# Attention scores from half of the array's rows: heads split over the partition halves, and the halves alternating between the two passes

## The chip, the cores and the metric

The kernel runs on one core of a Trainium2 chip. The metric is the time of the device in microseconds (us), the median of several executions. Engines are named as in the profile: PE is TensorE, PEld its weight loads, DVE VectorE, ACT ScalarE, POOL GpSimd and SP SyncE, which here only issues transfers.

## The reference

Eight batches of 512 tokens with 128 features go through two layers. Each layer normalizes, runs attention with 16 heads of 8 features, and a mixture of 8 experts beside it, and gates the one with the other.

```
# layer 0: causal attention with rotary positions, one expert per token
scores = einsum('bhqd,bhkd->bhqk', rope(Q), rope(K)) * 8**-0.5   ; scores = -inf above the diagonal
out    = einsum('bhqk,bhkd->bhqd', softmax(scores), V) @ wo.T
# layer 1: attention without a mask, keys serve as values, two experts per token and a shared one
attn = softmax(einsum('bhnd,bhmd->bhnm', q, k) * 128**-0.5) ; out = einsum('bhnm,bhmd->bhnd', attn, k)
```

## The kernel before

Each layer is the same sequence: projections of all eight batches, the routing of tokens to experts, attention of batches 0 to 3, the experts, attention of batches 4 to 7. Attention goes by **groups** of 4 heads, 4 groups to a batch, 16 groups to each half of a layer, 64 in all.

Queries and keys have 8 features, but are kept as sums of bf16 parts, so that a score is a product over 48 rows (`KS`); the second pass adds two rows that subtract the row's maximum (`KM` = 50). `Qs` and `Ks` hold them in partitions 0 to 49, one head of 512 tokens behind the other along the free axis; partitions 50 to 127 hold zeros, and every score matmul is given all 128 rows.

A group is seen twice by PE.

- The **first pass** (`first_pass`, L781 in layer 0, L787 in layer 1) makes scores with queries on the partitions, in PSUM banks 2 to 5. DVE takes the maxima of their rows (`row_max`, L1156 and L1162) and frees the banks by the semaphore `s_used`. There are 16 tiles of 128 queries in a group. Layer 0 has one maximum for each, over four banks in rotation, of 128, 256, 384 or 512 keys; layer 1 takes two tiles with one reduction, over two pairs of banks.
- The maxima are turned by PE (`m_T`, L794), split in two bf16 parts by ACT (`m_hi`, L602) and DVE (`m_lo`, L1168) and written into rows 48 and 49 of `Qs` by two transfers of SP (`maxima`, L309).
- The **second pass** goes by steps (`STEPS`): a matmul with keys on the partitions and 512 or fewer queries along the free axis (L856) into bank 0 or 1, in layer 0 with a second one of 128 columns that adds the causal mask (L861, identity times mask). ACT takes the exponential of the bank (L636). A step waits for the exponential of the step two before it (`exp_done`). Layer 0 has 11 steps a group: four heads at key tile 0, four at key tile 1, two and two at tile 2, all four at tile 3. Layer 1 has 16.
- `weighted_v` (L818) multiplies the exponentials by the values, once for each key tile; its four heads stand in four column strips of 32. `o_T` (L805) turns the finished output, which ACT has copied (`o_copy`, L607), and DVE normalizes it.

PE's instructions are in one order written out by hand (`attention` in the tensor block): in each step the second pass of group g, then a share of the first pass of group g+2, then at fixed steps (`SUMS`, `M_TURN`, `O_TURN`) a weighted sum, `m_T` or `o_T`. In layer 1 the weighted sums come behind steps 2, 6, 10 and 14, and the two tiles of one reduction are both made at an odd step. The two middle batches of each half are a loop with registers (`Fori`) on every engine, the others are written out.

POOL carries the values to their slots (`v_slot`, L470), which `weighted_v` waits for, and between them scatters tokens to the experts (L459) in the first half of a layer and gathers their results (L494) in the second.

## Time and profile before

| | us |
|---|---|
| median of 3 executions | 1272.39 (1271.06 to 1274.04) |
| span of the profiled execution, first to last instruction | 1268.8 |
| median less that span | 3.6 |
| PE matmul busy | 1135.5 (89%) |
| DVE busy | 866.3 (68%) |
| ACT busy | 682.7 (54%) |
| mean granted clock of TensorE | 0.956 |

The profiled execution's own time is its span; the profile has none for what lies around it, and 3.6 us is what separates it from the median. Matmuls overlap in the pipeline and their ends are modelled, so the distance between the starts of two matmuls says more than their durations. By stage: attention of layer 0 stands at 118 to 275 and 375 to 549 us, that of layer 1 at 682 to 890 and 1045 to 1263 us; the experts lie between the halves, and the projections ahead of the first one of each layer.

### The profile page before, as it was taken

How to read it: one execution, taken by the hardware profiler on the slowest of the kernel's cores; microseconds unless marked ns; L12 is line 12 of the kernel's file. 1: busy time of each engine (PE TensorE's matmuls, PEld its weight loads, DVE VectorE, ACT ScalarE, POOL GpSimd, SP SyncE). 2: the span in 40 equal slices, each digit the busy share in tenths (PEclk: the TensorE clock that was granted, in tenths of full speed). 3: DMA queues.
4: the chain of work that ended last, by engine and by line, in shares of the span. 5: the costliest groups of instructions: out<-in, count | busy, mean ns of one | idle time of the engine just before them, and what ended most of it. 6: DMA issues, size and time to landing. Idle time of an engine off the chain costs nothing. (4 is left out here: it accounts for less than half of the span.)

```text
span 1268.8 us, 25378 instructions
## 1 busy us (share of the span) xinstructions
PE 1135.5 (89%) x7376; PEld 602.9 (48%) x7376; DVE 866.3 (68%) x2027; ACT 682.7 (54%) x1217; POOL 353.6 (28%) x386
## 2 busy tenths in 40 slices
PE   4756999989999999679978999999999999989976
PEld 2432444449974444447642323232888882223221
DVE  7888788855557888243388878787544448767863
ACT  1331666642236666635534777777322237757785
POOL 6775500000017310132227730000000007776100
PEclk9886999999999999889987999999999999989998
DMA  9485321147854211514372221113688863321102
GB/s 281 162 253 153 85 44 39 40 106 195 220 149 101 51 39 28 155 37 167 136 187 66 79 65 27 39 27 85 178 213 216 215 184 77 89 51 35 27 13 66
DMA packets 125013, 138.94 MB, mean 110 GB/s; under 512 B 15747, under 2 KB 96131, under 8 KB 124933
## 3 DMA queue, kind: packets, MB, share of 16 engines
q1 hardware_dynamic: 118788, 125.37, 36.8%
q0 software_dynamic: 6144, 12.60, 3.8%
q8 instruction: 39, 0.64, 0.2%
q14 instruction: 42, 0.34, 0.1%
HBM read 81.28 MB, written 49.82 MB: 103 GB/s over the span
## 5 line engine op out<-in xcount | busy, mean ns | idle before, releaser
L636 ACT ACTIVATE PT<-ps 128x512 f32<-128x512 f32 (+1 forms) x864 | 482.0, 578 | 222.7 <-PE ps L861 99.4
L1162 DVE TENSOR_REDUCE mx<-ps 128x2 f32<-128x1024 f32 x256 | 306.3, 1219 | 83.3 <-PE ps L787 78.9
L856 PE MATMUL ps<-Qs,Ks 128*128 128x512 bf16 (+3 forms) x1024 | 336.1, 347 | 24.8 <-ACT PT L636 15.8
L1156 DVE CUSTOM_DVE_ANT_0 dump<-ps,cst 128x128 bf16<-128x128 f32 (+3 forms) x512 | 228.7, 485 | 54.1 <-PE ps L781 51.0
L856 PEld LDWEIGHTS ps<-Qs,Ks 128*128 128x128 bf16 x1024 | 98.1, 97 | 320.8 <-ACT PT L636 284.5
L818 PE MATMUL ps<-PT,Vs 128*32 128x512 f32 (+3 forms) x2048 | 233.4, 528 | 6.6 <-issue 5.5
L470 POOL COPY Vs<-v_sb 128x128 f32<-128x128 f32 (+1 forms) x64 | 18.6, 296 | 644.0 <-PE ps L818 315.7
L787 PE MATMUL ps<-Ks,Qs 128*128 128x512 bf16 x512 | 159.2, 395 | 6.2 <-DVE xn_sb L1041 3.6
L666 ACT ACTIVATE PT<-PT 128x1024 f32<-128x1024 f32 x62 | 65.6, 1058 | 182.1 <-DVE PT L1244 182.1
L1244 DVE TENSOR_TENSOR PT<-ps,we 128x1024 f32<-128x1024 f32 x62 | 75.9, 1225 | 98.9 <-PE ps L922 98.9
L781 PE MATMUL ps<-Ks,Qs 128*128 128x128 bf16 (+3 forms) x512 | 131.1, 310 | 8.8 <-DVE mx L1156 7.6
L932 PE MATMUL ps<-we,PT 128*128 128x128 f32 x992 | 123.3, 277 | 4.0 <-ACT PT L666 2.2
L932 PEld LDWEIGHTS ps<-we,PT 128*128 128x128 f32 x992 | 119.7, 193 | 13.1 <-issue 7.7
L922 PE MATMUL ps<-xeT,we 128*128 128x256 f32 x496 | 121.5, 388 | 1.9 <-DVE xeT L1239 1.8
L459 POOL DMA_INDIRECT xs_d<-xs_sb,pos x96 | 92.8, 966 | 28.2 <-issue 27.8
L861 PE MATMUL ps<-maskb,idbf 128*128 128x128 bf16 x512 | 98.6, 220 | 0.0
L922 PEld LDWEIGHTS ps<-xeT,we 128*128 128x128 f32 x496 | 90.3, 192 | 14.9 <-DVE xeT L1239 2.0
L818 PEld LDWEIGHTS ps<-PT,Vs 128*32 128x32 f32 x2048 | 41.3, 108 | 68.7 <-issue 52.1
L787 PEld LDWEIGHTS ps<-Ks,Qs 128*128 128x128 bf16 x512 | 49.0, 99 | 44.0 <-DVE mx L1162 13.2
L494 POOL DMA_INDIRECT yg_sb<-ys_d,pos x64 | 60.8, 950 | 18.7 <-issue 18.7
L781 PEld LDWEIGHTS ps<-Ks,Qs 128*128 128x128 bf16 x512 | 44.5, 99 | 39.3 <-DVE mx L1156 15.5
L861 PEld LDWEIGHTS ps<-maskb,idbf 128*128 128x128 bf16 x512 | 50.5, 99 | 6.7 <-issue 0.3
(158 smaller groups left out, 1094.4 us busy)
## 6 DMA issues: line engine op xcount, KB each, us to landing
we<-in_e_dram SPq DMA_DIRECT2D x62, 320.0 KB, 3.7
Qs<-qk_d SPq DMA_DIRECT2D x64, 192.0 KB
Ks<-qk_d SPq DMA_DIRECT2D x64, 192.0 KB
we<-in_e_dram SPq DMA_DIRECT2D x39, 258.0 KB, 2.9
xe<-xs_d SPq DMA_DIRECT2D x62, 128.0 KB, 3.3
ys_d<-ye SPq DMA_DIRECT2D x62, 128.0 KB, 3.5
xs_d<-zero SPq DMA_DIRECT2D x14, 512.0 KB, 6.0
qk_d<-part SPq DMA_DIRECT2D x16, 384.0 KB, 2.9
```

The costliest lines, as they stand in the source:

```text
L459: pool.indirect_dma_start(xs_d[L], bass.IndirectOffsetOnAxis(ap=pos[:, n:n + 1], axis=0), xs_sb[:, n % NT, :], None).then_inc(s["scattered ...
L636: act.activation(PT[:, kt % 2, hs[0]:hs[-1] + 1, q0:], src, ACT.Exp, scale=SCALE[L]).then_inc(s["exp_done"], 1)
L781: mm = pe.matmul(ps[:, 2 + n % 4, 0:(qt + 1) * P], Qs[:, g, h, qt * P:(qt + 1) * P], Ks[:, g, h, 0:(qt + 1) * P], start=True, stop=True)
L787: mm = pe.matmul(ps[:, 2 + qt, :], Qs[:, g, n // 2, qt * P:(qt + 1) * P], Ks[:, g, n // 2, :], start=True, stop=True)
L818: mm = pe.matmul(ps[h * VW:(h + 1) * VW, 6, q0:], Vs[:, g, kt, h, :], PT[:, kt % 2, h, q0:], start=(kt == 0), stop=(kt == TB - 1), skip_gr ...
L856: mm = pe.matmul(ps[:, bank, c0:c0 + 512 - q0], Ks[:, g, h, kt * P:(kt + 1) * P], Qs[:, g, h, q0:], start=True, stop=(L == 1), skip_group_ ...
L861: mm = pe.matmul(ps[:, bank, c0:c0 + P], idbf[:, :], maskb[:, :], start=False, stop=True, skip_group_check=True)
L922: mm = pe.matmul(ps[:, 2 + 2 * par + c // 2, c % 2 * U:(c % 2 + 1) * U], we[:, par, W_1 + c * P:W_1 + (c + 1) * P], xeT[:, par, :], start= ...
L932: mm = pe.matmul(ps[:, 6 + par, n * P:(n + 1) * P], hT[:, par, c, n * P:(n + 1) * P], we[:, par, W_2 + c * P:W_2 + (c + 1) * P], start=(c ...
L1156: dve.tensor_tensor_reduce(dump[:, P * qt * (qt + 1) // 2:P * (qt + 1) * (qt + 2) // 2], ps[:, 2 + n % 4, 0:N], cst[:, C_MASK + 512 - N:C_ ...
L1162: dve.tensor_reduce(mx[:, g, n // 2, qt:qt + 2], ps[:, 2 + qt:4 + qt, :], AX.X, ALU.max).then_inc(s["s_used"], 1)
L1244: dve.tensor_tensor(hb[:, par], ps[:, 2 + 2 * par:4 + 2 * par, :].rearrange("p a (c t) -> p (a c) t", c=2), we[:, par, W_B1:W_B1 + FC].uns ...
```

## The change

Every score matmul reads 48 or 50 rows in place of 128, in one of two tiles of 64 rows. Heads 0 and 1 of a group lie in partitions 0 to 49, heads 2 and 3 in partitions 64 to 113; `Qs` and `Ks` are half as long. With it go:

- the order of heads: steps of the second pass take heads 0, 2, 1, 3, and the first pass takes 2, 0, 3, 1, by query tiles in the outer order, so that a first-pass matmul mostly lies in the other half than the second-pass matmul of its step;
- in layer 0 the step of all four heads at key tile 3 becomes two of two heads (12 steps, one exponential more), and the causal mask, which must also stay within 64 rows, becomes two matmuls of 64 and 128 columns instead of one of 128;
- in layer 1 each step has one first-pass matmul, where each odd step had two; the wait for the maxima stands before the first tile of a pair;
- PE's loop over the middle batches is written out; those of the other engines stay;
- four transfers in place of two for `Qs` and `Ks` of a group and for its maxima, and none for the zero rows; one `memset` of `Ks` on POOL replaces one of `Qs` there and two of `Ks` on DVE; the constants grow by 320 columns.

```diff
-STEPS = ([(kt, [h]) for kt in (0, 1) for h in range(4)] + [(2, [0, 1]), (2, [2, 3]), (3, [0, 1, 2, 3])],
-         [(kt, [h]) for kt in range(4) for h in range(4)])
+HEADS = (0, 2, 1, 3)
+STEPS = ([(kt, [h]) for kt in (0, 1) for h in HEADS] + [(kt, hs) for kt in (2, 3) for hs in ([0, 1], [2, 3])],
+         [(kt, [h]) for kt in range(4) for h in HEADS])
...
+def half_rows(h, k):
+    return slice(64 * (h // 2), 64 * (h // 2) + k)
+def first_item(n):
+    return n // G, (2, 0, 3, 1)[n % G]
...
-                        src = qk_d[L][i, bb, :, g * G:(g + 1) * G, :].rearrange("o r h t -> (o r) h t")
-                        sp.dma_start(dstk[0:KS, g, :, :], src).then_inc(s[f"ld{g}"], 16)
-                    sp.dma_start(Qs[KS:KM, g, :, :], zq_d).then_inc(s[f"ld{g}"], 16)
+                        for h in (0, 2):
+                            src = qk_d[L][i, bb, :, g * G + h:g * G + h + 2, :].rearrange("o r h t -> (o r) h t")
+                            sp.dma_start(dstk[half_rows(h, KS), g, :, :], src).then_inc(s[f"ld{g}"], 16)
...
-                        dst = Qs[r:r + 1, g, :, :].rearrange("o h (q t) -> o (h q) t", t=P)
-                        sp.dma_start(dst, m[:, g, :]).then_inc(s[f"min{g}"], 16)
+                        for k in (0, 1):
+                            dst = Qs[64 * k + r:64 * k + r + 1, g, :, :].rearrange("o h (q t) -> o (h q) t", t=P)
+                            sp.dma_start(dst, m[2 * TB * k:2 * TB * (k + 1), g, :]).then_inc(s[f"min{g}"], 16)
...
-                    chain(pool.memset(Qs[:, :, :, :].rearrange("p g h t -> p (g h t)").bitcast(F32), 0.0))
+                    pool.memset(Ks[:, :, :, :].rearrange("p g h t -> p (g h t)").bitcast(F32), neg1).then_inc(s_setup, 1)
...
+                    qt, h = first_item(n)
+                    keys = (qt + 1) * P if L == 0 else TB * P
                     if L == 0:
                         wait(pe, s["s_used"], n_items * (4 * b + g) + n - 3)
-                        h, qt = n // TB, n % TB
-                        mm = pe.matmul(ps[:, 2 + n % 4, 0:(qt + 1) * P], Qs[:, g, h, qt * P:(qt + 1) * P],
-                                       Ks[:, g, h, 0:(qt + 1) * P], start=True, stop=True)
-                    else:
-                        wait(pe, s["s_used"], n_items * (4 * b + g) + n - 1)
-                        for qt in (n % 2 * 2, n % 2 * 2 + 1):
-                            mm = pe.matmul(ps[:, 2 + qt, :], Qs[:, g, n // 2, qt * P:(qt + 1) * P],
-                                           Ks[:, g, n // 2, :], start=True, stop=True)
-                    mm.then_inc(s["s_ready"], 1)
+                    elif n % 2 == 0:
+                        wait(pe, s["s_used"], n_items * (4 * b + g) + n // 2 - 1)
+                    bank = 2 + n % 4 if L == 0 else 2 + n // 2 % 2 * 2 + h // 2
+                    r = half_rows(h, KS)
+                    mm = pe.matmul(ps[:, bank, 0:keys], Qs[r, g, h % 2, qt * P:(qt + 1) * P], Ks[r, g, h % 2, 0:keys],
+                                   start=True, stop=True)
+                    if L == 0 or n % 2 == 1:
+                        mm.then_inc(s["s_ready"], 1)
...
-                                                   Ks[:, g, h, kt * P:(kt + 1) * P], Qs[:, g, h, q0:],
+                                                   Ks[r, g, h % 2, kt * P:(kt + 1) * P], Qs[r, g, h % 2, q0:],
...
-                                        mm = pe.matmul(ps[:, bank, c0:c0 + P], idbf[:, :], maskb[:, :],
+                                        pe.matmul(ps[:, bank, c0:c0 + 64], mk[r64, M_EA:M_EA + P], mk[r64, M_A:M_A + 64],
+                                                  start=False, stop=False, skip_group_check=True)
+                                        mm = pe.matmul(ps[:, bank, c0:c0 + P], mk[r64, M_EB:M_EB + P], mk[r64, M_B:M_B + P],
...
-                                    for n in range(i * n_items // n_steps, (i + 1) * n_items // n_steps):
+                                    for n in range(i * 16 // n_steps, (i + 1) * 16 // n_steps):
                                         first_pass(b + (g + 2) // NG, (g + 2) % NG, n)
...
-                    with pe.Fori(b0 + 1, b0 + HALF - 1) as b:
+                    for b in range(b0 + 1, b0 + HALF - 1):
...
-                            chain(dve.memset(Ks[64:P].rearrange("p g h t -> p (g h t)").bitcast(F32), 0.0))
...
-                    chain(dve.memset(Ks[0:64].rearrange("p g h t -> p (g h t)").bitcast(F32), neg1))
```

## Rows read from the trace of the kernel before

**Rows 1.** The page: busy time of each engine (share, instructions).

```profile
PE 1135.5 (89%) x7376; PEld 602.9 (48%) x7376; DVE 866.3 (68%) x2027; ACT 682.7 (54%) x1217; POOL 353.6 (28%) x386
```

**Rows 2.** The page's costliest groups: busy, mean ns of one, idle before, releaser.

```profile
L636 ACT ACTIVATE PT<-ps 128x512 f32<-128x512 f32 (+1 forms) x864 | 482.0, 578 | 222.7 <-PE ps L861 99.4
L1162 DVE TENSOR_REDUCE mx<-ps 128x2 f32<-128x1024 f32 x256 | 306.3, 1219 | 83.3 <-PE ps L787 78.9
```

**Rows 3.** Windows: length, then busy PE, PEld, DVE, ACT, POOL, granted clock, DMA.

```profile
118.00:264.00 146.00, 141.88 (x1270) 68.53 (x1268) 118.19 (x531) 94.46 (x195) 26.29 (x37) 0.99 0.22 51
662.00:682.00 20.00, 15.86 (x34) 2.80 (x35) 17.97 (x18) 1.54 (x2) 15.43 (x16) 0.52 0.15 50
683.00:884.00 201.00, 197.62 (x1090) 60.57 (x1088) 160.83 (x174) 153.56 (x286) 49.81 (x62) 1.00 0.21 52
1244.00:1260.00 16.00, 13.11 (x73) 2.92 (x65) 5.70 (x10) 12.25 (x24) 0.00 (x0) 1.00 0.22 66
```

**Rows 4.** Chain of waits, layer 1: one weighted sum in four.

```profile
1073.61 0.99 PE ps L818 x8
...
1086.21 1.00 PE ps L818 x8
...
1098.89 1.00 PE ps L818 x8
...
1111.64 1.00 PE ps L818 x8
```

**Rows 5.** Timeline of four steps of layer 1: start, duration, engine, line.

```profile
1090.40 0.39 PE L856 MATMUL ps<-Qs,Ks 128*128 128x512 bf16 x1
...
1090.63 0.59 PE L787 MATMUL ps<-Ks,Qs 128*128 128x512 bf16 x2
...
1090.83 2.32 ACT L636 ACTIVATE PT<-ps 128x512 f32<-128x512 f32 x4 [0.72 <-PE ps L856]
...
1091.26 2.35 DVE L1162 TENSOR_REDUCE mx<-ps 128x2 f32<-128x1024 f32 x2 [0.25 <-PE ps L787]
...
1091.48 0.10 PEld L856 LDWEIGHTS ps<-Qs,Ks 128*128 128x128 bf16 x1 [0.53 <-ACT PT L636]
...
1092.45 1.06 PE L818 MATMUL ps<-PT,Vs 128*32 128x512 f32 x8
...
1093.45 0.39 PE L856 MATMUL ps<-Qs,Ks 128*128 128x512 bf16 x1
```

**Rows 6.** Timeline of ACT in the four steps with the output's copy.

```profile
1084.03 0.59 ACT L607 COPY xT<-ps 128x512 f32<-128x512 f32 x1 [0.43 <-PE ps L818]
```

**Rows 7.** Timeline of PE in layer 1's last group, which has no first pass.

```profile
1244.72 0.60 PE L856 MATMUL ps<-Qs,Ks 128*128 128x512 bf16 x2
1245.80 0.88 PE L856 MATMUL ps<-Qs,Ks 128*128 128x512 bf16 x2 [0.47 <-ACT PT L636]
...
1247.60 0.60 PE L856 MATMUL ps<-Qs,Ks 128*128 128x512 bf16 x2
```

**Rows 8.** Timeline of POOL and PE where the gathers of layer 1 end.

```profile
1129.52 0.29 POOL L470 COPY Vs<-v_sb 128x128 f32 x1 [2.01 <-DMA xs_sb<-ys_d,pos]
...
1129.87 0.23 PEld L818 LDWEIGHTS ps<-PT,Vs 128*32 128x32 f32 x8 [5.81 <-issue]
```

**Rows 9.** Timeline of PE in a group of layer 0.

```profile
147.20 0.39 PE L856 MATMUL ps<-Qs,Ks 128*128 128x512 bf16 x1
...
148.04 0.39 PE L856 MATMUL ps<-Qs,Ks 128*128 128x512 bf16 x1 [0.29 <-ACT PT L636]
...
151.36 1.06 PE L818 MATMUL ps<-PT,Vs 128*32 128x512 f32 x8
...
156.94 0.39 PE L856 MATMUL ps<-Qs,Ks 128*128 128x512 bf16 x1
```

**Rows 10.** Timeline of SP in the same group.

```profile
151.26 0.51 SPq L309 DMA_DIRECT2D Qs<-mhi  x1
```

**Rows 11.** Timeline of DVE in the first projections.

```profile
26.68 3.47 DVE L1047 MEMSET Ks<- 64x4096 f32 x1 [0.91 <-issue]
```

More of the change, by code:

```diff
@@ L59 @@
 C_DESC, C_JU, C_J, C_NHALF, C_MASKT = 896, 904, 920, 960, 992
-NCONST = 992 + 128
+M_EA, M_EB, M_A, M_B, NMASK = 0, 128, 256, 320, 448
+NCONST = 992 + NMASK
 UE = NT * P // U
@@ L169, in build @@
         lg = sb("lg", [P, NT, E])
-        Qs = sb("Qs", [P, NG, G, TB * P], BF16)
-        Ks = sb("Ks", [P, NG, G, TB * P], BF16)
+        Qs = sb("Qs", [P, NG, 2, TB * P], BF16)
+        Ks = sb("Ks", [P, NG, 2, TB * P], BF16)
         PT = sb("PT", [P, 2, G, TB * P])
@@ L600, in m_hi @@
                     act.wait_ge(s["mT_ready"], NB * NG * L + 4 * b + g + 1)
-                    wait(act, s[f"min{g}"], BASE[L] + 32 * b)
+                    wait(act, s[f"min{g}"], BASE[L] + 64 * b)
                     act.copy(mhi[:, g, :], ps[0:G * TB, 7, 0:P]).then_inc(s["mh_ready"], 1)
@@ L902, in _ @@
                 for g in (0, 1):
-                    for n in range(n_items):
+                    for n in range(G * TB):
                         first_pass(0, g, n)
@@ L993, in _ @@
                     chain(dve.tensor_copy(oneb[:, :], cst[:, C_ONE:C_ONE + P]))
-                    chain(dve.tensor_copy(idbf[:, :], idb))
-                    chain(dve.tensor_copy(maskb[:, :], cst[:, C_MASKT:C_MASKT + P]))
+                    chain(dve.tensor_copy(mk[:, :], cst[:, C_MASKT:C_MASKT + NMASK]))
                 def norm(b, par):
@@ L1166, in m_lo @@
                     dve.wait_ge(s["mh_ready"], NB * NG * L + 4 * b + g + 1)
-                    wait(dve, s[f"min{g}"], BASE[L] + 32 * b)
+                    wait(dve, s[f"min{g}"], BASE[L] + 64 * b)
                     dve.tensor_tensor(mlo[:, g, :], ps[0:G * TB, 7, 0:P], mhi[:, g, :], ALU.subtract
@@ L1336, in layout @@
     const[:, C_MASK + 384:C_MASK + 512] = np.where(r[None, :] > r[:, None], -BIG, 0)
-    const[:, C_MASKT:C_MASKT + P] = np.where(r[:, None] > r[None, :], -BIG, 0)
+    low = r % 64
+    const[:, C_MASKT + M_EA:C_MASKT + M_EA + P] = low[:, None] == r[None, :]
+    const[:, C_MASKT + M_EB:C_MASKT + M_EB + P] = low[:, None] + 64 == r[None, :]
+    const[:, C_MASKT + M_A:C_MASKT + M_A + 64] = np.where(low[:, None] > r[None, :64], -BIG, 0)
+    const[:, C_MASKT + M_B:C_MASKT + M_B + P] = np.where(low[:, None] + 64 > r[None, :], -BIG, 0)
     const[:, C_DESC:C_DESC + E] = E - np.arange(E)
```

28 lines of the change are left out of this document (12 added, 16 removed).

## The prediction, made before the changed kernel was run

> **What bounds the kernel now.** First the page. PE is busy 89% of the span, DVE 68%, ACT 54% [rows 1], which invites the thought that a smaller load on PE comes back in full. The windows correct it: in attention of layer 1 PE is busy 98%, but ACT and DVE are at 76% and 80% of the same stretch [rows 3], so at most a fifth is to be had before another engine is full. The chain of waits and the timeline then show what sets the pace.
>
> In layer 1 a group takes 12.60 us where the batches are written out and 12.75 where they are a loop [rows 4]. The timeline of four steps [rows 5], counted from the second-pass matmul behind a weighted sum: first-pass pair at 0.23, exponential from 0.43, third step at 1.08, weighted sum at 2.05, next second-pass matmul at 3.05. The reader is to see that the third step did not wait for PE's own work: its weights stood idle for ACT. It comes 0.05 behind the end of the first exponential (0.43 + 0.60), with two banks in rotation. Only behind it does PE's work set the pace (0.97 to the weighted sum, 1.00 for the sum). A group is two such blocks of 3.05 and two that hold `m_T` or `o_T`, (12.60 - 6.10) / 2 = 3.25 on average.
>
> The best row for the change is the last group, which has no first pass at all [rows 7]: steps at 0, 1.08 and, by the 0.88 of two matmuls of which one takes 0.39, 1.57; next block at 2.88. **That is the floor: if the first pass cost PE nothing, a block of 3.05 would be 2.88.** Four first-pass matmuls are 0.88 of PE's time; 0.71 of it lies in waits for ACT and would be idle instead.
>
> **Part by part, layer 1.** I take it that two matmuls in different halves run side by side. The trace has none in row tiles; its nearest rows are the weighted sums, 8 matmuls of 512 columns in four column strips of 32, behind which PE goes on after 1.00 [rows 5]. One behind another they would take 8 x 0.22 = 1.76 at the least, by the 0.22 of a bf16 matmul of 512 columns (of the two in 0.59 each lasts 0.38, so they start 0.21 to 0.22 apart). So strips do run side by side. The two bounds for what a first-pass matmul adds are 0 and 0.22. I take 0, nearest to the strips. The Trainium skill (TensorE: Matmul & The Clock Gate, Part 3) says that tiles in different row groups start about 4 ns apart; the sum by it is the one below, and no row of this trace shows it for rows.
>
> The order is second pass half A, first pass B, second pass B, first pass A. So pairs form. But each reduction's pair is now made one tile per step, and the wait for the banks has moved forward: the tile at the fourth step needs the reduction that started at this block's first step. That is 0.43 + 1.22 for the reduction [rows 2] + 0.05 = 1.70, later than the exponential's 1.57. From there 1.31 to the next block, as in rows 7 (2.88 - 1.57). **A block is 3.01.** One in four has the copy of the output (0.59) ahead of its first exponential [rows 6]; that exponential starts at 0.62 instead of 0.43, and the block is 3.20. `o_T` (four transposes) and `m_T` fall into the idle stretch from 0.44 to 1.08 and cost nothing; without that cover 0.44 and 0.11. A group: 3 x 3.01 + 3.20 = 12.23, gain 0.37. PE's written-out loop removes the 0.15 between the two periods of rows 4 where it applied, which I put down to the register instructions of PE's queue: gain 0.52 (0.37 if they are ACT's or DVE's, 2 us in the sum).
>
> Sum for the first half, 8 groups of each: 3.0 + 4.1 = 7.1. In the second half nothing counts before 1129.5: POOL is still gathering, and PE waits 5.8 us for the values of the seventh group [rows 8]; a faster PE waits longer. Left are 5.6 groups that were in the loop and 2 written out (the last two have no first pass): 2.9 + 0.7 = 3.6. Layer 1: **-10.7**.
>
> **Layer 0.** In time of matmuls the halves overlap less, because a step is now three matmuls in one half (scores, mask of 64, mask of 128), and PE issues in order: the first-pass matmul can start only behind the last of them, and the next step lies in its own half. Walking the issue order of a group in columns of 2.4 GHz, second pass 5,120, masks 3,072, first pass 5,120; of these 13,312 the overlap leaves 9,728, against 12,288 before: 1.07 us less if 64 columns cost half of 128, 0.64 if as much. What takes it back: (a) the third step waits for ACT, 0.85 behind the second [rows 9], as before; (b) up to the first weighted sum (4.16 us [rows 9]) three further waits for exponentials and for the output's copy stay, and I get 3.95; (c) the first pass now goes by query tile, so the narrow tiles come first, and between the weighted sums of key tiles 0 and 1 stand 1,664 columns where there were 1,280, and one more exponential of 256 columns and one more round of PE and ACT follow. My walk ends at 9.65 to 9.9 against 9.74 [rows 9]. I take +0.05 for each of the 30 groups with a first pass, and 0.5 for the masks of the last groups: **+2**. The bounds are -0.4 and +0.3 a group, -12 and +9.
>
> **The rest.** SP: two more transfers of the maxima, about 0.5 each. In layer 0 the first leaves at 151.26 [rows 10], the last at about 152.8, and rows 48 and 49 are waited for at the next group's step 0, one step before 156.94 [rows 9]: hidden, and about 1 late if that cover went. The loads come a group ahead. The second `memset` of DVE, 3.47 and 0.91 idle before it [rows 11], goes; but POOL's chain of reciprocal roots and rotations paces these stages, and 320 more columns of constants land ahead of it. I take 0, between 0 and -4. PE's code is longer, but straight; the written-out batches run no slower than the looped ones [rows 4].
>
> Total: -10.7 + 2 = -8.7. The profiled execution's 1268.8 would become 1260.1; the same 3.6 outside makes **1263.7**, against a median of 1272.4.
>
> **The skill against the change.** The trace has ACT and DVE at 76% and 80% [rows 3] and ACT's latency on the path. The Trainium skill (TensorEngine Tiling (Array Packing), PSUM Bottleneck) says that tiling speeds up TensorE but not what empties PSUM. By it the gain is the floor's, not the columns'; rows 7 agree (2.88, not 2.2).
>
> **Rivals.**
>
> 1. *More comes back*: the reduction is ready in time, blocks reach 2.88 (0.13 x 4 x 23.6 groups = 12 less), or layer 0 reaches its lower bound (12 less). One of the two gives about 1252. Speaks for it: rows 7. Against: the wait worked out above.
> 2. *A wash*: the halves run side by side, but a new round through ACT and the masks cost 0.3 in layer 0 (+9): 1271. Speaks for it: waits for ACT already split that group.
> 3. *The halves do not overlap* (other side). Then the spread first pass hurts: first-pass tile at 0.23, reduction ready at 0.23 + 0.42 + 1.22 + 0.05 = 1.92, block 1.92 + 1.31 = 3.23, 0.18 worse for three blocks in four. Layer 1: 16 x 0.55 - 8 x 0.15 = 7.6 in the first half, 7.6 x 0.55 - 5.6 x 0.15 = 3.3 in the second (before 1129.5 the 5.8 of slack takes it). Layer 0: mask 16 x 0.03 to 0.06 and nothing hidden, +0.5 x 30 = 15. **1298**. It decides from about 9 us of its 26 on, that is once less than two thirds of a first-pass matmul are hidden. Speaks against: the strips.
> 4. *Every change of half drains the array.* Going into and out of a weighted sum costs 0.09 (0.31 where a 512-column matmul needs 0.22). Paid at all 32 changes of a layer-1 group it is a block of 3.5, +1.8 a group, and as much in layer 0: about 1360. Speaks against: the strips start together. The Trainium skill (TensorEngine Tiling (Array Packing), Key Properties) has a drain for a change of mode, not of tile, which would leave it out.
> 5. *The clock falls* to its lower level in attention, since PE is less busy. In the prologue, with first passes only, it is granted 0.52 [rows 3]; At half the clock PE's own work is twice as long; with the pairs a group of 12 becomes one of some 16, in 64 groups: about 1500. Against: the last group, as sparse as the pairs would be, holds 1.00 [rows 3].
>
> **How the numbers follow.** Forecast 0.50 (own range 1257 to 1269), rival 1 0.10, rival 2 0.14, rival 3 0.18, rival 4 0.05, rival 5 0.03. Faster by over 0.2% (2.5 us, about what a measurement here can tell from none) holds the first two, 0.60, and a little of the second rival: 0.62; same 0.12; slower 0.26. The range goes from rival 1 (1250) to rival 3 (1299) and leaves out about a tenth.
>
> **What would show it.** First and second-pass matmuls of layer 1 starting within some ns of each other; blocks of 3.01, with the tile of the fourth step behind a wait for DVE, not ACT; groups of 12.2 with no difference between batches; a longer wait for POOL at the seventh group of the second half, which still ends about 84 us behind that half's start; groups of 9.7 in layer 0. I am wrong if starts stay 0.22 apart, if L856 idles for DVE in layer 0, or if the clock row shows less than 1.00 there.

## The result, and the profile of the changed kernel

The changed kernel takes 1299.78 us (median of 4 executions, 1290.7 to 1305.58) against 1273.22 for the kernel before on the same chip: a ratio of 1.0222, 95% interval 1.0187 to 1.0257. It is **slower by 2.2%**, where 1263.7, 0.7% faster, was forecast. The profiled execution has a span of 1288.8 us and lies at the low end of the range, so the traces show 20.0 of the median's 26.6 us. The four executions stand in the order of their mean granted clock: 1290.70 at 0.934, 1295.48 at 0.932, 1304.07 at 0.922 and 1305.58 at 0.919.

First the page of the changed kernel: PE's busy time, the granted clock by slices of a fortieth of the span, and the two costliest groups (those of [rows 1] and [rows 2]).

```profile
PE 1086.9 (84%) x7887; PEld 560.5 (43%) x7888; DVE 855.3 (66%) x2024; ACT 672.2 (52%) x1249; POOL 351.5 (27%) x386
...
PEclk9785999999999999789995899999999999989987
...
L642 ACT ACTIVATE PT<-ps 128x512 f32<-128x512 f32 (+1 forms) x896 | 470.9, 565 | 247.1 <-PE ps L871 104.8
...
L1166 DVE TENSOR_REDUCE mx<-ps 128x2 f32<-128x1024 f32 x256 | 303.9, 1219 | 80.3 <-PE ps L793 77.2
```

PE is busy for 49 us less, and the kernel is slower. No engine is busy for longer. So look at how the work was laid out, and then at the clock. The layout first, in the timeline of a block of layer 1 in the changed kernel (the answer to [rows 5]); L864 is the second pass, L793 the first.

```profile
1098.98 0.39 PE L864 MATMUL ps<-Qs,Ks 50*128 50x512 bf16 x1
1098.98 0.60 PE L793 MATMUL ps<-Ks,Qs 48*128 48x512 bf16 x2
...
1099.44 2.36 DVE L1166 TENSOR_REDUCE mx<-ps 128x2 f32<-128x1024 f32 x2 [0.21 <-PE ps L793]
...
1100.05 0.39 PE L864 MATMUL ps<-Qs,Ks 50*128 50x512 bf16 x1 [0.47 <-ACT PT L642]
1100.06 0.39 PE L793 MATMUL ps<-Ks,Qs 48*128 48x512 bf16 x1
1100.54 0.39 PE L864 MATMUL ps<-Qs,Ks 50*128 50x512 bf16 x1
1100.72 0.39 PE L793 MATMUL ps<-Ks,Qs 48*128 48x512 bf16 x1
1101.04 1.06 PE L825 MATMUL ps<-PT,Vs 128*32 128x512 f32 x8
1102.03 0.39 PE L864 MATMUL ps<-Qs,Ks 50*128 50x512 bf16 x1
```

The pairs start within 0.01 us of each other: the halves do run side by side. The tile of the fourth step stands 0.18 behind its partner: it needs the banks of this block's first reduction, which ends at 1100.66 (1099.44 + 1.22), 0.06 ahead of it. The block is 3.05. Every weighted sum of key tile 0 in the chain of waits (the answer to [rows 4]) is 12.37 behind the last:

```profile
1073.31 0.99 PE ps L825 x8
...
1085.68 0.99 PE ps L825 x8
...
1098.05 0.99 PE ps L825 x8
...
1110.42 1.00 PE ps L825 x8
```

In layer 0 the halves overlap in a way that the prediction had left out. This is one step there (L869 and L871 are the two mask matmuls):

```profile
200.90 0.39 PE L864 MATMUL ps<-Qs,Ks 50*128 50x512 bf16 x1
200.91 0.23 PE L793 MATMUL ps<-Ks,Qs 48*128 48x128 bf16 x1
201.12 0.19 PE L869 MATMUL ps<-mk 64*128 64x64 bf16 x1
201.15 0.21 PE L871 MATMUL ps<-mk 64*128 64x128 bf16 x1
```

In the program the first-pass tile stands behind both masks of its step. Here it starts 0.01 behind the score matmul, 0.21 ahead of the first mask: it lies in the other half, and did not wait for the masks in front of it.

Now the windows (the columns are those of [rows 3]; the third from the end is the granted clock). The first fence is the kernel before in attention of layer 0, up to the group with the gates, the second the changed kernel.

```profile
119.00:265.00 146.00, 141.58 (x1270) 68.32 (x1268) 117.68 (x529) 95.16 (x196) 25.33 (x36) 1.00 0.22 53
375.00:507.00 132.00, 128.24 (x1160) 61.84 (x1160) 106.49 (x479) 85.80 (x178) 43.60 (x53) 1.00 0.24 55
```

```profile
119.00:265.00 146.00, 135.97 (x1427) 62.03 (x1427) 111.61 (x502) 90.49 (x198) 26.10 (x37) 0.94 0.17 51
163.50:166.90 3.40, 3.33 (x24) 1.10 (x21) 1.59 (x8) 1.47 (x4) 0.00 (x0) 0.50 0.01 2
391.00:523.00 132.00, 123.34 (x1308) 56.45 (x1308) 101.09 (x456) 82.38 (x182) 38.19 (x47) 0.96 0.18 51
682.30:700.00 17.70, 8.98 (x30) 1.50 (x30) 16.68 (x16) 1.54 (x2) 13.41 (x14) 0.50 0.17 53
700.00:716.00 16.00, 15.01 (x59) 2.46 (x58) 10.01 (x11) 8.55 (x17) 12.27 (x14) 0.50 0.17 54
717.00:902.00 185.00, 158.59 (x1031) 40.40 (x1031) 150.42 (x166) 138.39 (x269) 38.40 (x50) 1.00 0.17 51
1250.00:1262.00 12.00, 8.12 (x29) 1.91 (x29) 4.77 (x10) 9.21 (x15) 0.00 (x0) 0.50 0.17 44
```

The clock fell where it had held. In layer 0 it goes to the lower of its two levels (0.50, that is 1.2 of 2.4 GHz) in short single stretches like that at 163.5, in six of the 27 plain groups (all but the first and the last of each half and the one with the gates); one weighted sum shows it best, at 204.79, of eight matmuls of 512 columns that take 1.06 elsewhere:

```profile
204.79 1.94 PE L825 MATMUL ps<-PT,Vs 128*32 128x512 f32 x8
```

In layer 1 the low clock of the first passes ahead of the loop [rows 3] goes on through its first group, to 716. In the steady part (717 to 902) it is 1.00, with PE busy only 86%, while PE is busy 93% in those groups of layer 0 that hold no low stretch. So the clock is not lowest where PE idles most. Why the pairs hold the upper level in layer 1 and not in layer 0 is not shown.

By the starts of the exponentials that open each group, the 20.0 us between the two profiled executions divide like this (us; the last row but one ends where the last exponential starts):

| stretch | before | changed | difference |
|---|---|---|---|
| layer 0, first half, to its last group | 145.13 | 153.25 | +8.1 |
| layer 0, second half, to its last group but one | 134.94 | 141.44 | +6.5 |
| that group, with the gates | 21.74 | 24.70 | +3.0 |
| layer 1, first half: first group | 11.75 | 16.25 | +4.5 |
| the next 14 groups | 177.60 | 173.21 | -4.4 |
| its last group and the experts | 173.59 | 176.10 | +2.5 |
| second half, to the wait for POOL's gathers and past it (7 groups) | 95.10 | 93.74 | -1.4 |
| 7 more groups | 88.88 | 86.60 | -2.3 |
| the last two, with the gates | 30.50 | 33.73 | +3.2 |
| all else | | | +0.2 |

A group of layer 0 takes 9.87 (9.69 to 9.75 before), and 11.15 to 11.30 if a low stretch falls into it; the first takes 10.76 (9.16). The wait of [rows 8] is as it was, 84 us behind that half's start (1065.69):

```profile
1149.76 0.29 POOL L476 COPY Vs<-v_sb 128x128 f32 x1 [1.97 <-DMA xs_sb<-ys_d,pos]
```

```profile
1150.12 0.23 PEld L825 LDWEIGHTS ps<-PT,Vs 128*32 128x32 f32 x8 [5.94 <-issue]
```

The +2.5 at the experts I don't ascribe to the change: in the ten kernels below that kept their clock this stretch took 170.7 to 176.6, and 176.1 in run 2, whose groups are those of before. Its cause was not looked into. It has to be kept in mind below: differences of a few us between whole kernels can lie in such stretches, and the groups say more.

### The profile page after: what moved, and what is told of

Its sections match the earlier page's. It is cut to its first block and busy times, and to the rows that moved or that the text cites. A ratio compares the mean times of both kernels' runs of the same rounds, so it can differ in the third digit from the quotient of the medians.

```text
span 1288.8 us, 25972 instructions
## 1 busy us (share of the span) xinstructions
PE 1086.9 (84%) x7887; PEld 560.5 (43%) x7888; DVE 855.3 (66%) x2024; ACT 672.2 (52%) x1249; POOL 351.5 (27%) x386
## 3 DMA queue, kind: packets, MB, share of 16 engines
q0 software_dynamic: 6144, 12.60, 3.4%
## 5 line engine op out<-in xcount | busy, mean ns | idle before, releaser
L864 PE MATMUL ps<-Qs,Ks 50*128 50x512 bf16 (+3 forms) x1024 | 323.6, 357 | 80.0 <-ACT PT L642 67.3
L793 PE MATMUL ps<-Ks,Qs 48*128 48x512 bf16 (+3 forms) x1024 | 318.4, 362 | 19.9 <-DVE mx L1159 8.6
L1159 DVE CUSTOM_DVE_ANT_0 dump<-ps,cst 128x384 bf16<-128x384 f32 (+3 forms) x512 | 228.6, 485 | 70.9 <-PE ps L793 65.8
L825 PE MATMUL ps<-PT,Vs 128*32 128x512 f32 (+3 forms) x2048 | 247.0, 556 | 10.4 <-issue 5.7
L864 PEld LDWEIGHTS ps<-Qs,Ks 50*128 50x128 bf16 x1024 | 85.2, 94 | 390.0 <-ACT PT L642 307.9
L793 PEld LDWEIGHTS ps<-Ks,Qs 48*128 48x128 bf16 x1024 | 86.2, 94 | 42.9 <-DVE mx L1166 14.5
L871 PE MATMUL ps<-mk 64*128 64x128 bf16 x512 | 96.9, 219 | 0.0
L869 PE MATMUL ps<-mk 64*128 64x64 bf16 x512 | 88.9, 195 | 0.0
L871 PEld LDWEIGHTS ps<-mk 64*128 64x128 bf16 x512 | 48.0, 99 | 25.1 <-issue 2.8
L613 ACT COPY xT<-ps 128x512 f32<-128x512 f32 x64 | 37.3, 583 | 20.9 <-PE ps L825 20.9
```

The source lines that it names most:

```text
L793: mm = pe.matmul(ps[:, bank, 0:keys], Qs[r, g, h % 2, qt * P:(qt + 1) * P], Ks[r, g, h % 2, 0:keys], start=True, stop=True)
L825: mm = pe.matmul(ps[h * VW:(h + 1) * VW, 6, q0:], Vs[:, g, kt, h, :], PT[:, kt % 2, h, q0:], start=(kt == 0), stop=(kt == TB - 1), skip_gr ...
L864: mm = pe.matmul(ps[:, bank, c0:c0 + 512 - q0], Ks[r, g, h % 2, kt * P:(kt + 1) * P], Qs[r, g, h % 2, q0:], start=True, stop=(L == 1), ski ...
L869: pe.matmul(ps[:, bank, c0:c0 + 64], mk[r64, M_EA:M_EA + P], mk[r64, M_A:M_A + 64], start=False, stop=False, skip_group_check=True)
L871: mm = pe.matmul(ps[:, bank, c0:c0 + P], mk[r64, M_EB:M_EB + P], mk[r64, M_B:M_B + P], start=False, stop=True, skip_group_check=True)
L1159: dve.tensor_tensor_reduce(dump[:, n % 4, 0:N], ps[:, 2 + n % 4, 0:N], cst[:, C_MASK + 512 - N:C_MASK + 512], 1.0, -3.0e38, ALU.add, ALU.m ...
```

## The experiments

Two theories. **A**: the granted clock depends on how many of the array's rows the matmuls use; a score matmul of 48 or 50 rows is little work for it even where PE is busy. **B**: the clock fell because PE idles more, now that the pairs overlap, and the rows have no part in it.

**1. Rows alone.** The kernel before, its layout and order untouched, each score matmul reading 48 or 50 of its rows.

```diff
-   Qs[:, g, h, qt * P:(qt + 1) * P], Ks[:, g, h, 0:(qt + 1) * P]
+   Qs[0:KS, g, h, qt * P:(qt + 1) * P], Ks[0:KS, g, h, 0:(qt + 1) * P]
...
-   Ks[:, g, h, kt * P:(kt + 1) * P], Qs[:, g, h, q0:]
+   Ks[0:KM, g, h, kt * P:(kt + 1) * P], Qs[0:KM, g, h, q0:]
```

> The kernel before with one edit: score matmuls read rows 0 to 47 (first pass) and 0 to 49 (second pass), heads, order and layout as they were. Nothing can overlap, since all lie in the same half. Theory A (what PE loses in the clock comes from how few rows of the array are in use): groups keep 12.6 to 12.75 us in layer 1 and 9.7 in layer 0, but the clock falls in single stretches in layer 0 or stays low longer at the start of attention; 2 to 12 us slower. Theory B (the clock falls because PE idles between its matmuls): this kernel idles no more than before, so the clock rows stay as they were, within 1 us. Theory C (the loss in layer 0 is a drain at each change between a 64-row and a 128-row matmul): here the mask keeps 128 rows behind each score matmul of 50, so layer 0 would be far slower, some 1.5 us or more a group.

Measured: 1917.07 (1914.75 to 1918.85), 1.5077 of before (1.504 to 1.511). The page of this run, then its windows over attention of layers 0 and 1:

```profile
PE 1808.4 (94%) x7375; PEld 687.6 (36%) x7376; DVE 887.8 (46%) x2027; ACT 706.7 (37%) x1217; POOL 353.5 (18%) x386
...
PEclk9855555557975555568985555555599965555555
```

```profile
120.00:440.00 320.00, 320.00 (x1305) 92.21 (x1303) 128.12 (x543) 106.27 (x203) 24.60 (x36) 0.50 0.11 25
...
1016.00:1380.00 364.00, 364.00 (x1088) 80.70 (x1086) 165.99 (x174) 158.51 (x286) 49.77 (x62) 0.50 0.12 30
```

PE has no idle time at all in these windows, and the clock is 0.50 in both. The only edit is the number of rows, and `Qs` holds zeros in the rows left out (`Ks` does from row 64 on; its rows 50 to 63 hold -1), so that they add nothing to a score. B, by which rows have no part in it, is refuted, and A holds, at far more than the size expected (2 to 12 us). The Trainium skill (TensorE: Matmul & The Clock Gate, Part 1, What's actually happening) says that the gate is set by how busy PE has been; these windows differ from that, busy 320.00 of 320.00 at 0.50, so here the rows count too.

**2. PE's loop written out, alone.**

```diff
-                    with pe.Fori(b0 + 1, b0 + HALF - 1) as b:
+                    for b in range(b0 + 1, b0 + HALF - 1):
```

> The kernel before with only PE's loop over the middle batches written out. All theories: the 0.15 between looped and written-out groups of layer 1 goes if it is PE's registers: 8 groups in the first half and 5.6 in the second, 2.0 us faster (1271). If it is registers of ACT or DVE: 0. In layer 0 no change.

Measured: 1270.89 (1266.06 to 1274.18), 0.9994 (0.9981 to 1.0008). The middle groups of layer 1 stay at 12.75, so the 0.15 between the two periods of [rows 4] is not PE's.

**3. Work for the full array in layer 0.** The changed kernel and, in each group of layer 0, one matmul of 448 columns and 128 rows whose result nobody reads.

```diff
+                                if L == 0 and i == 1 and not last:
+                                    wait(pe, s["norm_done"], 4 * b + g - 1)
+                                    pe.matmul(ps[:, 7, 0:NMASK], mk[:, 0:P], mk[:, :], start=True, stop=True)
```

> The changed kernel with one more matmul in each group of layer 0: 448 columns over all 128 rows, into the bank of the transposes, behind step 1, where PE waits about 0.47 us for ACT; it serves only to keep the array in use. Theories A and B (the single stretches of low clock in layer 0 come from too little work of the array at the head of a group): they go, 6 stretches of about 1.4 us each, so 6 to 9 us faster than the changed kernel, and its executions agree better with each other; groups keep 9.87. If the low stretches have another cause: they stay, and the group is 9.9 to 10.1.

Measured: 1289.79 (1284.85 to 1300.04), 1.0132 of before (1.0088 to 1.0175), so 10 us less than the changed kernel by the medians, with 31 matmuls more. The ranges of the two overlap (1290.7 to 1305.58 there), and the traces are of the slowest execution here (1300.04) and of the fastest there, so the size is uncertain. Most groups of layer 0 are 9.86 to 9.89, and three low stretches lie inside them (groups of 11.41, 10.19 and 11.34) where there had been seven; the expectation had all of them go. Adding work did not make it slower, and probably made it faster, so time on PE was not what was missing. The run doesn't tell A from B: the added matmul uses all rows, and it also fills idle time (PE is busy 96% in a group, 93% before).

**4. Halves in layer 1 alone**, layer 0 as before (PE's loop written out).

```diff
+                                    r, hh = (slice(0, P), h) if L == 0 else (half_rows(h, KM), h % 2)
-                                                   Ks[:, g, h, kt * P:(kt + 1) * P], Qs[:, g, h, q0:],
+                                                   Ks[r, g, hh, kt * P:(kt + 1) * P], Qs[r, g, hh, q0:],
```

> The change in layer 1 alone: layer 0 as before (128 rows, 11 steps, one mask matmul, PE's loop written out), layer 1 in halves. If layer 0 holds the loss (its groups 9.87 against 9.74, and the clock): layer 0 takes what it took before, layer 1 gains 0.23 in 8 + 2 and 0.38 in 8 + 5.6 groups (7.4 us) less the slow start of its attention (4.5 us while the clock stays low): about 1270. If the clock costs as much in layer 1 as in layer 0: 1273 to 1280.

Measured: 1264.8 (1262.9 to 1270.09), 0.9955 (0.9937 to 0.9974): faster than before, and than the 1270 expected. Its windows ahead of layer 1's loop, in its first group, and at the end:

```profile
659.00:680.00 21.00, 10.09 (x34) 1.63 (x34) 19.24 (x21) 1.54 (x2) 15.39 (x19) 0.50 0.13 45
680.00:696.00 16.00, 15.01 (x59) 2.46 (x58) 10.01 (x11) 8.62 (x17) 12.47 (x14) 0.50 0.16 54
...
1225.00:1257.00 32.00, 22.64 (x94) 5.04 (x94) 9.12 (x17) 22.73 (x39) 0.00 (x0) 0.68 0.17 50
```

Layer 0 has its 9.68 and 9.74 again and no single low stretch inside a group. What is lost in layer 1 lies at its edges: first groups of 16.25 and 13.53, then 15.13 and 13.67 in the second half. These edges take back the whole gain: summed by groups as in the table, attention of layer 1 takes 1.0 more than before. The 3.1 by which the two traces differ lie outside it, 1.9 in layer 1's last group and experts and 1.3 in layer 0's; why is not shown.

**5. The changed kernel with 64 rows in the second pass**, the added rows of `Qs` zero. Attention has the same instructions, order and overlap; the setup has one `memset` more.

```diff
-                                    r, r64 = half_rows(h, KM), half_rows(h, 64)
+                                    r, r64 = half_rows(h, 64), half_rows(h, 64)
...
+                    pool.memset(Qs[:, :, :, :].rearrange("p g h t -> p (g h t)").bitcast(F32), 0.0).then_inc(s_setup, 1)
```

> The changed kernel, with one thing different: the second-pass score matmuls read 64 rows of each half instead of 50 (rows 50 to 63 of Qs are zero, so the scores are the same). No instruction is added to the attention, none is moved, and a matmul lasts as long. Theory A (the granted clock falls where TensorE uses too few rows of its array): some of the single low-clock stretches of 3.4 us inside layer 0's groups go, the groups stay at 9.87 without one, and the kernel is 3 to 10 us faster than the changed one: 1290 to 1297, 1.014 to 1.020 of before. Theory B (the clock falls because TensorE idles between pairs, rows have no part in it): idle time is the same, so the stretches and the time are too, 1299 to 1301, 1.022 of before.

Measured: 1283.58 (1282.8 to 1284.51), 1.0097 (1.0082 to 1.0111): **16 us less than the changed kernel for multiplying zeros**, more than A had said (3 to 10). The ranges do not overlap; the traces, with the changed kernel's fastest execution, show 6.1 of it. The same three stretches as above:

```profile
119.00:265.00 146.00, 135.99 (x1439) 62.01 (x1434) 112.36 (x506) 92.26 (x203) 25.90 (x37) 0.95 0.17 51
391.00:523.00 132.00, 118.52 (x1309) 55.05 (x1309) 100.67 (x447) 86.12 (x185) 36.95 (x46) 0.99 0.17 48
...
700.00:716.00 16.00, 13.47 (x74) 2.85 (x74) 11.95 (x13) 11.39 (x23) 12.04 (x14) 0.85 0.24 74
```

Most of what is low in the first of them is now its first group (12.87, with the clock low to 131.4); one single stretch is left there, at 233.7. Of the six low stretches in the plain groups of layer 0 one is left, and PE is busy for the same 93% of a plain group in both kernels. It is the cleanest form of the proof, since nothing in attention but the number of rows differs from the changed kernel.

**6. The order alone**: heads 0, 2, 1, 3, first pass by query tiles, 12 steps, every score matmul still at 128 rows with one mask matmul. Two things had to change with it: DVE writes what nobody reads of its maxima to another buffer, and waits for the projections before attention of layer 0, which so starts 4.1 later than before (122.81). So the total is not the price of the order; the groups are.

```diff
-                        mm = pe.matmul(ps[:, 2 + qt, :], Qs[:, g, n // 2, qt * P:(qt + 1) * P],
-                                           Ks[:, g, n // 2, :], start=True, stop=True)
+                        mm = pe.matmul(ps[:, 2 + n // 2 % 2 * 2 + h // 2, :], Qs[:, g, h, qt * P:(qt + 1) * P],
+                                       Ks[:, g, h, :], start=True, stop=True)
```

> The kernel before with the new order and nothing of the halves: heads 0, 2, 1, 3, first-pass tiles by query tile with the heads changing, 12 steps instead of 11 in layer 0, 16 tiles dealt over the steps in layer 1 with a maximum after each second one, TensorE's loop written out; every score matmul still reads 128 rows, one mask matmul of 128 columns for a head. It is what the changed kernel would be if halves neither overlapped nor lowered the clock. Rival 3 of the prediction priced it at 9.9 to 10.2 for a group of layer 0 and 12.9 to 13.1 for one of layer 1, 1285 to 1298 in all. Theory A: no low-clock stretch inside the groups of layer 0 (rows in use as before), layer 1 about 12.75 to 13.1, so the overlap was worth 0.4 to 0.7 in each of layer 1's 32 groups. Theory B (idle time lowers the clock): the 12-step layer 0 has more idle time than before, so single stretches come there as in the changed kernel. What would be new to both: groups of 12.4, the order and not the overlap having made layer 1 shorter.

Measured: 1288.3 (1286.42 to 1289.83), 1.0133 (1.0119 to 1.0148). Its windows over layer 0's first half and layer 1's, then its weighted sums in the chain of waits:

```profile
119.00:265.00 146.00, 136.99 (x1213) 68.14 (x1227) 118.66 (x529) 94.07 (x204) 24.72 (x36) 0.99 0.22 51
...
700.00:889.00 189.00, 183.23 (x970) 52.49 (x987) 145.58 (x157) 133.94 (x260) 41.35 (x53) 1.00 0.19 47
```

```profile
1091.17 0.99 PE ps L826 x8
...
1094.43 0.99 PE ps L826 x8
...
1097.67 1.00 PE ps L826 x8
```

Compare 119 to 265 with the changed kernel: PE is busy 136.99 here and 135.97 there, the clock 0.99 and 0.94, and no low stretch lies inside a group of this window. B would have led to some here too, unless 1% of idle time decides: PE is busy 94% of a plain group here and 93% there. Run 5, at the same 93%, closes that gap. And it prices the parts. Layer 1's blocks are 3.25 (rival 3 had 3.23) and its groups 13.17, so the overlap is worth 0.80 a group (0.4 to 0.7 expected) and the order costs 0.42 to 0.57 of it. Layer 0's groups are 9.84 and 9.90 against 9.87: there the halves, with the second mask matmul that they need, are worth **nothing**, and the order costs 0.15. Whether a gain and a cost cancel within that nothing is not shown.

**7. Layer 1 alone, with full-array work at its edges**: matmuls of 512 columns and 128 rows, results unread, between the first-pass tiles ahead of the loop, in the first group of either half, and while ACT computes the gates of either layer.

```diff
+                def keep(bank, count, g=0):
+                    for _ in range(count):
+                        pe.matmul(ps[:, bank, :], Ks[:, g, 0, 0:P], Ks[:, g, 0, :], start=True, stop=True)
...
+                        if L == 1 and n % 2 == 1:
+                            keep(6, 2, g)
...
+                                if L == 1 and first and i < 6:
+                                    keep(6, 1, g)
+                                if final and g == 2 and i == 2:
+                                    pe.wait_ge(s["s_used"], n_items * NG * NB)
+                                    keep(5 if L == 0 else 2, 22, g)
```

> Halves in layer 1 alone, as in the run before (1264.8, 0.9955 of before), and added to it matmuls of 512 columns and 128 rows whose results nobody reads, only where TensorE would stand idle or run few rows: two behind every second first-pass tile ahead of layer 1's loop (32), one in each of the first six steps of the first group of either half of layer 1, and 22 while the gates are computed on ScalarE, in the last batch of either layer. Theory A: the low-clock stretches at 659 to 700 and 1045 to 1062 go or shrink to 20 and 3 us, so that the first groups take 13 to 14 instead of 16.25, 13.53, 15.13 and 13.67, and the stretch at 1226 to 1240 does too: 5 to 12 us less, 1253 to 1260, 0.987 to 0.992 of before. The rival: the added matmuls only lengthen TensorE's work where they stand (some 60 of 0.22 to 0.43 us), the clock stays low for another reason (it is low after any idle stretch), and the time is 1265 to 1280.

Measured: 1262.52 (1257.85 to 1265.21), 0.9927 (0.991 to 0.9944), short of A's 1253 to 1260. The added matmuls are 88, not the 60 of the expectation, since the six stand in two groups and the 22 in two layers.

```profile
659.00:680.00 21.00, 18.34 (x71) 4.13 (x72) 19.53 (x18) 3.13 (x5) 15.95 (x19) 0.84 0.15 51
680.00:690.00 10.00, 8.77 (x56) 1.96 (x54) 7.80 (x9) 7.33 (x15) 7.56 (x9) 1.00 0.17 56
...
1216.00:1252.00 36.00, 31.48 (x124) 7.41 (x124) 9.12 (x17) 23.37 (x39) 0.00 (x0) 0.64 0.15 44
```

The start is repaired (first group 12.24 for 16.25), the end is not: behind the gates come two groups with no first pass and 50 rows in the second, and the clock is low from 1225.8 to the end. What the second half gained in its first groups went into its wait for POOL (20.50 at the seventh group, 15.59 in run 4).

**8. The kernel before with the same added matmuls** (the edit of run 7 on it, two behind each first-pass item ahead of layer 1's loop).

> The kernel before, with TensorE's loop written out (which alone gave 0.9994) and the same added matmuls in the same places as in the run with halves in layer 1. It shows what these matmuls are worth without halves. Theory A: before has little to win (its low stretches in layer 1 are 20 us around 663 to 683, 10 us at 1233 and 7 at 1127): 1264 to 1271, 0.994 to 1.000 of before, so that what the filled version with halves gains beyond this comes of the halves. If the added matmuls are as much worth here as there, the halves themselves have nothing to do with it; if this is slower than before by over 5 us, the added matmuls cost what they take.

Measured: 1267.23 (1264.61 to 1270.33), 0.9976 (0.9964 to 0.9989). So the added matmuls give 0.24% to the old kernel, and what run 7 has beyond that comes with the halves in layer 1. Not all of it is attention, though: there run 7's trace is only 0.3 shorter than before, since its low end takes back what its groups gained.

**9. Layer 1 alone, with 64 rows in the second pass**, nothing added.

```diff
-                                    r, hh = (slice(0, P), h) if L == 0 else (half_rows(h, KM), h % 2)
+                                    r, hh = (slice(0, P), h) if L == 0 else (half_rows(h, 64), h % 2)
```

> Halves in layer 1 alone, as in the run at 1264.8 (0.9955 of before), with its second-pass score matmuls reading 64 rows instead of 50 (the added rows of Qs are zero). No matmul is added. Theory A (rows in use): of the low-clock stretches of that run the ones in layer 1's attention shrink (659 to 700, 1045 to 1062, 1226 to 1252), the first groups take 13 to 15 instead of 16.25 and 15.13, and the time is 1257 to 1263, 0.988 to 0.993 of before. If rows mattered only in layer 0, where they gave 16 us: no change, 1264 to 1266. What the second half of layer 1 gains ahead of its seventh group may be lost in that group's wait for GpSimd's gathers, as seen in every run so far.

Measured: 1260.26 (1257.69 to 1262.84), 0.9926 (0.9901 to 0.995). One number in one line is worth as much as run 7's added matmuls (the intervals of runs 4 and 9 overlap, so the groups are the better evidence); the first group is 13.44 and the second 12.37, the second half's first 11.23. Attention of layer 1 takes 5.8 less than before in the trace, where it took 1.0 more in run 4.

**10. Both**: run 9 with the added matmuls of run 7.

> The same with 64 rows in the second pass, and the 60 added matmuls of the filled runs (32 among the first-pass tiles ahead of layer 1's loop, six in the first group of either half, 22 while the gates are computed, in either layer). Theory A: in the filled run at 1262.5 the clock went low again after the gates, at 1225.8, and stayed low for the last two groups, where no first pass runs and the second pass read 50 rows; with 64 rows it stays at 1.00 there, the last group takes 11 to 12 instead of 16, and the time is 1253 to 1258, 0.985 to 0.990 of before. If the low end of that run had another cause (the wait for the gates itself): 1261 to 1264 again.

Measured: **1257.71** (1256.23 to 1259.47), 0.9908 (0.9885 to 0.9931), the fastest of all kernels here. The same stretches again, the last up to the end of attention as in run 7:

```profile
658.00:680.00 22.00, 19.31 (x76) 4.41 (x77) 20.20 (x19) 4.11 (x8) 16.95 (x19) 0.85 0.16 54
680.00:692.00 12.00, 10.30 (x67) 2.38 (x66) 9.17 (x10) 8.79 (x17) 8.99 (x10) 1.00 0.25 80
...
1214.00:1245.00 31.00, 24.53 (x128) 7.01 (x130) 10.12 (x18) 25.08 (x42) 0.00 (x0) 0.94 0.17 52
```

The end now holds 0.94 where it had 0.64, by 14 more rows of zeros. The wait for the gates is still there, and the clock still falls behind it (1224.4 to 1227.8), but it comes back; in run 7 it stayed low. So the wait alone doesn't make the low end.

**11. ACT's and DVE's loops written out** in the kernel before, PE's left.

```diff
-                    with act.Fori(b0 + 1, b0 + HALF - 1) as b:
+                    for b in range(b0 + 1, b0 + HALF - 1):
...
-                    with dve.Fori(b0 + 1, b0 + HALF - 1) as b:
+                    for b in range(b0 + 1, b0 + HALF - 1):
```

> The kernel before with the loops of ScalarE and VectorE over the middle batches written out, TensorE's left as a loop (written out alone it changed nothing: 0.9994, looped groups of layer 1 still 12.75). If the 0.15 by which the looped groups of layer 1 are longer than the others (12.75 against 12.60) belongs to the loops of these two engines, those groups become 12.60 and the time falls by about 2, to 0.998 of before; if it belongs to the wait at the seventh group and the second half loses half of it, 1.5. If it belongs to neither, 12.75 and 1.000 again. The prediction had counted on TensorE's loop for it.

Measured: 1269.38 (1265.75 to 1271.06), 0.999 (0.9976 to 1.0005). The middle groups of layer 1 are now 12.60 like the others: the 0.15 was ACT's and DVE's. Those of layer 0 went the other way, from 9.69 to 9.75 like the others there, so that hardly anything is left in the sum.

**12. 64 rows alone**: run 1 with 64 rows in each score matmul, no pairs.

```diff
-   Ks[0:KM, g, h, kt * P:(kt + 1) * P], Qs[0:KM, g, h, q0:]
+   Ks[0:64, g, h, kt * P:(kt + 1) * P], Qs[0:64, g, h, q0:]
```

> The kernel before with every score matmul reading 64 rows in place of 128, same layout, order and places: the run at 48 and 50 rows (1917, all of attention at a granted clock of 0.50) with 14 to 16 rows more, all zero. Theory A: rows in use decide, but 64 of 128 with no second half beside it is still few, so the clock is low in most or all of attention: 1700 to 1920, with the low stretches ending at the groups that have most full-row work if it is under 1900. If it was not the number of rows but reading an odd part of a quarter of the array (48 and 50 are no multiples of 32), the clock is 1.00 and the time 1271.

Measured, one execution: 1859.82. That odd parts of a quarter of the array were to blame is refuted. Windows of the first half of layer 1, of the first groups of its second half, and of the rest of that half:

```profile
1016.00:1380.00 364.00, 364.00 (x1087) 80.66 (x1085) 165.61 (x174) 157.93 (x286) 49.24 (x62) 0.50 0.12 30
1557.00:1622.00 65.00, 64.60 (x345) 18.11 (x345) 50.78 (x56) 49.07 (x90) 49.59 (x55) 1.00 0.37 84
1662.00:1840.00 178.00, 172.22 (x517) 36.92 (x515) 74.24 (x85) 84.19 (x148) 15.06 (x17) 0.50 0.08 19
```

The same instructions run at either level. Behind the experts, which use the whole array, the second half starts at 1.00 and keeps it (groups of 12.94 to 13.1) until PE waits for POOL's gathers; there the clock falls (1627.7) and does not come back in the 230 us that are left (groups of 23.12). The first half started low behind its slow first passes and stayed low. With 48 and 50 rows (run 1) the second half fell at once. The groups at 1.00 also price theory C of run 1's expectation, a drain at each change between few rows and 128: place by place they are 0.34 to 0.35 longer than before's (12.94 against 12.60), far from the 1.5 that it would have put into layer 0.

## Why the prediction was wrong, point by point

- **The overlap was right in its mechanism, and its gain a third too large.** Pairs start together, and the block's limits are ACT and the wait for DVE at the fourth step. A block is 3.05 for the 3.01 forecast, one with the output's copy 3.20 (3.20 forecast; 1091.79 to 1094.99 in the chain), a group 12.37 for 12.23: the tile behind the reduction stands at 1.74, not 1.70, and the next block 1.31 behind it, as forecast. The gain was over-sized all the same: it is 0.23 and 0.38 a group in place of 0.37 and 0.52, which makes 7.5 of the sum's 10.7 even at a clock of 1.00.
- **The loop's 0.15 was put down to the wrong engine** (runs 2 and 11). The gain came all the same, since in the changed kernel a group is paced by the pairs and has 12.37 in the looped batches too.
- **The wait for POOL was right**: 84 us behind the second half's start, whatever PE gains ahead of it. Run 7 shows it again: 4.9 more in that wait.
- **Layer 0 without the clock came near, by a wrong walk.** 9.87 lies in the 9.65 to 9.9 of the walk, 0.08 above the 9.79 taken. Against before it is 0.12 to 0.19 a group, since the looped ones had 9.69 and not 9.74, or 4 to 5 us where +2 was forecast. The walk let a first-pass matmul start only behind the masks of its step. The trace has it ahead of them: a first-pass matmul starts between a score matmul and its mask in 171 of 463 cases, in the kernel before in none. That left room for more overlap than was walked, and still the group is longer: run 6 has the pairs gain nothing net there, and the new order (twelve steps, tiles by query) cost 0.15. So the near hit is in part luck, and why the overlap brings nothing in layer 0 is not shown.
- **SP and the setup** cost next to nothing, as taken: the four transfers of the maxima are issued by 156.4, 3.6 ahead of the next group (a pair of them takes 1.33, not 0.5 each), and attention starts 1.0 later.
- **The step that failed is the fifth rival**: "*The clock falls* to its lower level in attention ... Against: the last group, as sparse as the pairs would be, holds 1.00", with a chance of 0.03. The last group [rows 7] is as sparse in time, but its matmuls read 128 rows. The argument compared idle time, and the edit changed rows. Nor was idle time what told: the pairs of layer 1, with PE busy 86%, held 1.00, and the groups of layer 0, at 93%, did not. It also priced the rival as all or nothing (about 1500); what came lies between, short stretches in layer 0 and long ones where a half starts or ends. Its price for a group at the low level, some 16, was right: the first group of layer 1 took 16.25. In the traces attention of layer 0 came to +17.6 in place of +2, of which by run 6 the order is 4 to 5, and the clock most of the rest, and attention of layer 1 to -0.3 in place of -10.7. The prediction's last sentence had named the sign, a clock row below 1.00, and the sum gave it no weight. Fourteen rows of zeros more in one of the two passes took 16 us of the loss back (run 5), and with layer 0 left alone the kernel became faster (runs 9 and 10: 0.9926 and 0.9908, that is -9.4 and -11.7, of which the added matmuls account for 3 in run 10, going by run 8). That this looks like the forecast's -10.7 for layer 1 is in part luck: of the 10.1 and 14.1 between the traces and before's, attention of layer 1 holds 5.8 and 7.6, its last group and experts 2.4 each, and the rest lies ahead of layer 1's attention.
- **Rival 3's 1298 is met by luck.** The measured 1299.8 stands beside it, but its path did not come: starts are 0.01 apart, not 0.22, and a block of layer 1 is 3.05, not 3.23. The kernel that does follow its path, run 6, has blocks of 3.25 and takes 1288.3.
- What still lies between run 5 and run 9 (21.7 us, 1.0097 against 0.9926; 24.0 between their traces) is only in part explained. Attention of layer 0 holds 13.9: some 3.5 in the plain groups, 4.1 in the first (12.87 against 8.77), 1.4 in one with a low stretch, 0.8 in one that is longer without one, 3.9 in the group with the gates. Another 4.3 lie in the two stretches behind the halves of layer 0's attention and 5.3 in layer 1's last group and experts, where no experiment looked.

## What to carry to other kernels

Before cutting the rows of a matmul, ask what else keeps the array in use: zeros in unused rows are free in time (a matmul of 512 columns takes 0.39 with 128 rows and with 50) and can be what holds TensorE at its upper clock, and a busy PE is no sign that the clock is safe. If two halves are to be paired, let the matmuls read all 64 rows of theirs (runs 5 and 9 did so in the second pass), price the order that pairing needs by itself, since it can cost as much as the pairs give (layer 0 here), and look at the edges, where only one of the two streams runs. Judge such a change by the distance between starts within a window of known clock, and by the clock row beside it; each alone would have told half of it.

## What the hardware showed that was not expected

- The granted clock answers to the rows that matmuls read, zeros included: 0.50 in nearly all of attention at 48 and 50 rows, with PE busy 364.00 of 364.00 (run 1); 1.00 at 128 rows with the same instructions [rows 3].
- What went before decides which level is kept: the same groups at 64 rows ran at 13.0 us and 1.00 behind full-array work and at 23.12 and 0.50 after one wait, for 230 us (run 12).
- Adding matmuls that nobody reads made a kernel faster by 3 us (run 8), and another by about 10 (run 3, with overlapping ranges).
- A matmul in one half of the rows can start ahead of matmuls in the other half that stand before it in the program, here by 0.21 us.
- Loops of ACT and DVE with registers cost a group 0.15 in layer 1 and save 0.06 in layer 0 (run 11).
